# Order of TensorE's work inside a slot of a fused scan and FFN kernel: pair sums, products and delta's matmul

### What does this kernel compute?

```python
x_dbl = einsum('ke,bel->bkl', x_proj_w, u)
dt_lo, Bm, Cm = x_dbl[:, :32], x_dbl[:, 32:48], x_dbl[:, 48:]
delta = softplus(einsum('er,brl->bel', dt_proj_w, dt_lo) + dt_proj_b[None, :, None])
A = -exp(A_log)
def step(state, xs):                        # scanned over the 1024 time steps
    d_t, B_t, C_t, u_t = xs
    dA = exp(d_t[..., None] * A)
    state = state * dA + (d_t * u_t)[..., None] * B_t[:, None, :]
    y_t = einsum('ben,bn->be', state, C_t)
...
y = (y + D[None, :, None] * u) * silu(z)
x = x + swapaxes(y, 1, 2)
x = x + ffn(layernorm(x))                   # top-2 of 8 experts, then out @ w3.T + b3
```

### What was edited?

In batches 1 to 3 and all slots but the last, TensorE's product `2q + 4` is issued behind the pair sums of its slot instead of ahead of them. In batch 0 that order is as it was. In every eighth step (steps 8 and 16 of each batch) delta's matmul moves from the scheduled work early in slot 3 to the end of slot 2, behind the sum and, in batches 1 to 3, ahead of the product; in the other steps it stays in slot 2 where it was. No instruction is added or left out.

```diff
@@ Schedule.scan
             if g + 1 < ALL:
-                self.add(b, t + 1 + conv_slot(st), "v", st)
+                self.add(b, t + 2, "v", st)
@@ TensorE, slot
-                    elif what == "v":
+                    elif what == "v" and conv_slot(st) == 1:
                         bo, th2, j2 = chunk_block(g + 1)
                         before_softplus(TH * bo + th2, j2, count(b, *name))
-                if b < NB and q != SLOTS - 1:
+                if b == 0 and q != SLOTS - 1:
                     times_b_at(N * g + 2 * q + 4)
                 if late(b, t, 0):
                     sum_pair(g - 1, PAIRS - 1)
...
                 if b < NB and q >= 2:
                     sum_pair(g, q - 1)
-                if b < NB and q == SLOTS - 1:
+                for what, *a in PLAN.slots[b][t]:
+                    if what == "v" and conv_slot(st) == 2:
+
+                        bo, th2, j2 = chunk_block(g + 1)
+                        before_softplus(TH * bo + th2, j2, count(b, what, *a))
+                if b < NB and (b or q == SLOTS - 1):
                     times_b_at(N * g + 2 * q + 4)
```

### Where does the old version spend its time?

One profiled execution on the slowest core, in us unless ns is written; L12 is line 12 of the kernel. 1 busy time (PEld: TensorE's weight loads), 2 busy tenths in 40 slices (PEclk: granted clock), 3 DMA queues, 4 the chain that ended last, 5 costly groups with the idle time before them and its releaser, 6 DMA issues.

```text
span 2452.3 us, 34926 instructions
## 1 busy us (share of the span) xinstructions
PE 2094.2 (85%) x11828; PEld 1319.2 (54%) x11828; DVE 2036.7 (83%) x2540; ACT 1609.0 (66%) x2381; POOL 1543.2 (63%) x1089
## 2 busy tenths in 40 slices
PE   6799889987968987997968997898896898798899
PEld 2677677765654553445655554444665465344344
DVE  5899699979887898989888799998888789899311
ACT  2677876766669869656758877855665856864500
POOL 0688687767765775667756676576775577577111
PEclk9899999999989988998989997899898998899899
DMA  5311615655513844565621554566461174467612
GB/s 175 131 35 61 233 52 173 196 183 198 189 52 112 285 154 128 167 217 194 238 81 69 196 212 143 160 223 203 154 233 29 57 259 145 156 214 281 226 56 73
DMA packets 201892, 388.94 MB, mean 159 GB/s; under 512 B 30801, under 2 KB 96337, under 8 KB 201714
## 3 DMA queue, kind: packets, MB, share of 16 engines
q1 hardware_dynamic: 198544, 386.23, 46.8%
q10 hardware_dynamic: 3170, 0.47, 0.1%
HBM read 352.56 MB, written 34.08 MB: 158 GB/s over the span
## 4 chain that ended last, share of the span: by engine, by line
PE 40%; DVE 21%; issue 18%; ACT 16%; POOL 3%; DMA 1%; DVEq 1%; SPq 0%; ACTq 0%; POOLq 0%
DVE h L1619 10%; PE dense L1238 10%; PE dense L1060 8%; PE dense L1046 6%; ACT dA L1345 5%; PE dense L1000 4%; DVE dense L1595 3%; ACT L1314 3%; PE dense L1221 3%; POOL h L942 2%; PE dense L1012 2%; DVE u L1458 2%; PE dense L1163 2%; PE dense L1067 2%; ACT hs L1432 1%
## 5 line engine op out<-in xcount | busy, mean ns | idle before, releaser
L942 POOL TENSOR_TENSOR h<-h,Cb 128x1024 f32<-128x1024 f32 x512 | 1209.3, 2363 | 371.7 <-DVE h L1619 345.6
L1345 ACT ACTIVATE dA<-delta,Av 128x512 f32<-128x512 f32 x1024 | 699.8, 716 | 352.9 <-DVE h L1619 350.2
L1619 DVE TENSOR_TENSOR_SCAN h<-dA,dense 128x512 f32<-128x512 f32 x512 | 596.3, 1204 | 84.6 <-PE dense L1060 75.4
L1619 DVE TENSOR_TENSOR_SCAN h<-dA,state,dense 128x512 f32<-128x512 f32 x512 | 627.9, 1264 | 23.2 <-PE dense L1060 9.1
L1060 PE MATMUL dense<-ident,h 128*128 128x128 f32 x4096 | 577.1, 291 | 33.0 <-POOL h L942 32.9
L1060 PEld LDWEIGHTS dense<-ident,h 128*128 128x128 f32 x4096 | 505.7, 152 | 161.1 <-issue 88.0
L1046 PE MATMUL dense<-Bb,duT 128*128 128x128 f32 x2432 | 364.8, 299 | 171.4 <-DVE h L1619 166.7
L1595 DVE TENSOR_TENSOR dense<-dense,Bb 128x512 f32<-128x512 f32 x720 | 458.2, 682 | 0.8
L1046 PEld LDWEIGHTS dense<-Bb,duT 128*128 128x128 f32 x2432 | 322.1, 207 | 253.2 <-issue 251.4
L1238 PE MATMUL dense<-w3h,xT 128*128 128x512 f32 x832 | 383.6, 597 | 0.8 <-DVE xT L1576 0.8
L936 POOL COPY state<-h 128x2 f32<-128x2 f32 x256 | 47.5, 186 | 311.2 <-DVE h L1619 309.4
(11 more groups left out here) (169 smaller groups left out, 2051.4 us busy)
## 6 DMA issues: line engine op xcount, KB each, us to landing
sww<-in_sw SPq DMA_DIRECT2D x167, 512.0 KB, 4.2
Cb<-bc_scratch SPq DMA_DIRECT2D x64, 512.0 KB, 6.6
Bb<-bc_scratch SPq DMA_DIRECT2D x59, 512.0 KB, 5.0
w3h<-in_sw SPq DMA_DIRECT2D x52, 512.0 KB, 8.8
w3h<-in_w3T SPq DMA_DIRECT2D x52, 512.0 KB, 5.2
row<-x_scratch SPq DMA_DIRECT2D x40, 512.0 KB, 4.5
xz<-in_x SPq DMA_DIRECT2D x64, 256.0 KB, 4.4
xt<-in_x SPq DMA_DIRECT2D x64, 256.0 KB, 4.2
```

The source lines that it names most:

```text
L942: e.tensor_tensor(h[:, s:s + 2, :], h[:, s:s + 2, :], Cb[:, 2 * q:2 * q + 2, :], ALU.mult).then_inc(prod_done, 1)
L1345: e.activation(dA[:, i % RA, :], delta[:, st % 2, :], ACT.Exp, scale=Av[:, j * N + n:j * N + n + 1]).then_inc(dA_done, 1)
L1619: e.tensor_tensor_scan(h[:, 2 * ((PAIRS * g + q) % RH) + n % 2, :], dA[:, (N * g + n) % RA, :], dense[:, BANKS.bank[("product", g, n)], :] ...
```

### How fast was the old version?

| what | value |
|---|---|
| time, median of 3 runs | 2456.9 us (2456.63 to 2459.13) |
| the profiled execution's own time | 2453.99 us |
| its span | 2452.3 us |
| TensorE matmul (PE) busy | 2094.2 us, 85% |
| TensorE weight load (PEld) busy | 1319.2 us, 54% |
| VectorE (DVE) busy | 2036.7 us, 83% |
| ScalarE (ACT) busy | 1609.0 us, 66% |
| GpSimd (POOL) busy | 1543.2 us, 63% |
| granted TensorE clock, mean | 0.935 of full speed |

### What was expected?

The prediction took VectorE's scans to set the pace of the slots. It summed 2456.9 - 52 - 20 = 2385 us, lifted by 2 us to 2387 us, with a range of 2366 to 2418.

### What happened to the run time?

Change in run time: -2.4%.

The changed kernel takes 2397.9 us (2397.37 to 2398.38), the kernel before 2456.8 us beside it: ratio 0.9763, 95% interval 0.9746 to 0.9780, 58.9 us less. The time lies inside the range of the prediction, 11 us above its point.

What follows compares the result with a forecast made beforehand.

Steps and rivals of the forecast that it cites:

- three quarters of a wait of 68.9 us, 52 us, come back by the order: First eight steps of batches 1 to 3: sums ahead of the product recover 52 of VectorE's 68.9 us wait.
- the quarter that stays: Rest of the 68.9 us: TensorE has hardly any gaps in slots 3 to 7 and will be waited for there again.
- delta's matmul at the end of slot 2 of every eighth step gives 20 us: Matmul done about 3.5 us earlier; seven steps with a successor give some 2.8 us each, 20 us, on VectorE's path.
- these two gains: The 52 us from sums ahead of products and 20 us from delta's matmul, both subtracted from 2456.9 us.
- slots 0 and 4 cost 2 us: Products of slots 0 and 4 now stand behind a sum that waits for GpSimd; forecast lifted by 2 us.
- The strongest way to end slower: Sums wait longer for GpSimd, product late for its scan; 24 steps, three slots lose 0.3 us each: 2478 us; slower 0.02.

### Why the forecast held, and where its terms were off

**The main cause.** The change made the kernel 58.9 us faster (2456.8 to 2397.9 us). Most of that is the order in slot 2 (the scan runs in 64 steps, 16 to a batch, of 8 slots each): with it alone the kernel took 2401.8 us, 55.3 us less. There the scan of slot 3 needs the buffers of a pair that TensorE has still to sum, and before the change TensorE first idled for a scan of slot 2, then made a product that only slot 4 reads, then the sums. In the fourth step of batch 1 VectorE stood 3.70 us for that before and 0.87 us after; over the first eight steps of batches 1 to 3, 71.9 us before and 19.0 us after. The forecast named this wait and this mechanism, and both hold.

What it did not name is TensorE's clock. In that fourth step the product and the sums ran at half clock in the kernel before (2.04 and 3.18 us). Where the same order ran at full clock, as in the sixth step (1.13 and 1.91 us), VectorE waited 1.53 us and not 3.70. With the order in slot 2 alone, the same 11828 matmuls kept TensorE busy for 2061.1 us instead of 2094.2, at a mean granted clock of 0.951 instead of 0.935. So part of the 55.3 us likely came with the higher clock; no run measured it apart.

**That three quarters of a wait of 68.9 us, 52 us, come back by the order.** In slot 2 alone the order gave 55.3 us, a little more than this. In all three slots it gave 44.1 us, and the difference is the loss in slots 0 and 4, below. (The 68.9 us were read from windows that leave out the wait of one step; it is 71.9 us in the whole steps.) The reason that was given for the quarter that stays, that TensorE would be waited for again in slots 3 to 7, does not hold in the step that was read for it, one that gained little: in the sixth step of batch 1 the wait of 1.53 us for the sum and of 0.68 us for the softplus became one of 2.31 us for the softplus. ScalarE, whose gelu stands between two table loads of 1.28 us each, was the next in line, not TensorE. Over the whole kernel the order alone took 54.3 us off the waits for the sums and lengthened those for the softplus from 46.8 to 58.0 us. The Trainium skill, ScalarE: Activation LUTs, section "What ACT_TABLE_LOAD costs", puts the load itself at about 1283 ns; the loads of this trace agree, with a mean of 1283 ns.

**That delta's matmul at the end of slot 2 of every eighth step gives 20 us on VectorE's path, 2.8 us in each of seven steps.** Moved alone, it gave 19.3 us, and VectorE's wait for the softplus went down by 19.2 us (46.8 to 27.6). The seven steps themselves became 1.0 to 2.6 us shorter, 15.0 us together, so the total came out nearer than the price of one step; where the rest came from is open.

**That these two gains add up.** Not quite: 55.3 and 19.3 us make 74.6 us, and the order in slot 2 together with delta's move gave 67.9 us (2456.6 to 2388.7 us). The forecast had 72 us for the two.

**That slots 0 and 4 cost 2 us, by products that stand behind a sum which waits for GpSimd.** This was the step that failed. Together they cost 9.2 us (2388.7 to 2397.9 us). With the 4 us by which the two gains fell short of 72 us, that is the 11 us between the forecast and the measured time. Slot 0's new order costs 14 us: with its product ahead of the sum again, the kernel took 2383.8 us against 2397.9 us. Slot 4's gives 5 us (2388.7 us without, 2383.8 us with it).

In the two steps read closely it is not the lateness of the product that costs. In the second step of batch 1 the sum of slot 0 does wait 1.54 us for GpSimd, but the product behind it starts at the same time in both orders (564.99 and 564.97 us). What differs is when TensorE idles, and when its clock falls: in the changed kernel it is at 0.50 while slot 2's 16 matmuls of sums run, which take 3.62 us, and the scan waits 1.05 us; with slot 0 put back it is at 1.00, they take 1.91 us, and the scan does not wait. In the eighth step of batch 3 a product of the FFN in slot 1 runs at half clock in the changed kernel (5.75 us against 3.60), and the scan behind it waits 4.06 us against 1.04. Over the kernel, the same 11828 matmuls keep TensorE busy for 2085.5 us in one and 2058.2 us in the other, at a mean granted clock of 0.939 and 0.953. Slot 2's sums took their shortest time, 1.91 us, in 12 or 13 of the first eight steps of batches 1 to 3, 24 in all, in the three kernels that have slot 0's new order, and in 18 or 19 of them in the three that have slot 2's new order without it. That the order of slot 0 costs 14 us is shown by the run; that the clock carries the loss is read from these traces, and was not tested by itself.

The two levels are 1.2 and 2.4 GHz. The Trainium skill, TensorE: Matmul & The Clock Gate, section "What's actually happening", says that the gate is set "based on how busy the PE has been recently". The second step of batch 1 agrees with it: the clock fell after TensorE had idled 3.49 us on end in one order, and 1.54, 0.86 and 1.83 us in the other. In the eighth step of batch 3 with slot 0 put back, TensorE idled 2.17 us on end and the clock stayed at 1.00.

**The strongest way to end slower**, that the sums wait longer for GpSimd than the product had for the scan, did not come. TensorE's sums do wait longer for GpSimd (42.2 us against 32.9 us before), but its products wait less for scans (104.1 against 166.7 us).

**TensorE's share of the time.** At 85 to 87% busy it looks like the limit. With slot 2's product made twice behind the sums, 25 us more matmul work, the kernel took 2407.9 us, 10 us more. So its work counts in part, where a scan waits for it, and not by its total.

### What carries over to other kernels?

On an engine that works its list in order, look for an instruction that waits for something late and is needed late, ahead of one that is ready and is needed at once; swap these two, and time each such swap by itself, since of the three slots reordered here one gave 55.3 us, one 5 us, and one cost 14 us. When a wait is removed, read from the same step which wait is next (here the softplus, 2.31 us), and count only the difference. And when idle time of TensorE is moved, read the granted clock of the critical matmuls behind it in both traces, not the mean of the kernel.

### What did the runs show of the hardware that was not expected?

The order of two groups of matmuls can change the time of a stretch 8 us later, though the product in it starts at the same time in both orders: 16 matmuls of 128x128 fp32 took 3.62 us at the granted clock of 0.50 and 1.91 us at 1.00. In the slots before, TensorE had idled in shorter pieces in the first case (1.54, 0.86 and 1.83 us) and once for 3.49 us in the second, where the clock fell 3 us earlier and was back in time. The longer single idle stretch went with the shorter time, and in another step a single one of 2.17 us went with no fall of the clock at all. Which pattern keeps the clock up was not tested.
